# Attention scores of a decoder layer: from three bf16 parts in 64-row halves to two float32r parts in 32-row strips

**Profiler page.** How to read it: one execution, slowest core, us unless ns; L and a number is a source line. 1 busy time by engine, 2 the same in 40 slices (tenths; PEclk the granted TensorE clock), 3 DMA queues, 4 the chain that set the end, 5 groups by cost and what they waited for, 6 DMA issues and landing times.

```text
span 201.9 us, 4269 instructions
## 1 busy us (share of the span) xinstructions
PE 188.9 (94%) x1422; PEld 120.4 (60%) x1422; DVE 150.8 (75%) x276; ACT 137.5 (68%) x263; POOL 95.3 (47%) x169
## 2 busy tenths in 40 slices
PE   2999999899999899899999999999999999999991
PEld 1775565588846332244298654378276544999990
DVE  7754999999599988989716999975988346433783
ACT  3368788779977973878967286798667993760600
POOL 8202755984753006132448042347822623697632
PEclk9999999999999957999999999999999999999998
DMA  4647792159750000000539000000000000000011
GB/s 134 185 143 190 154 206 80 36 117 218 199 94 0 5 0 2 1 5 4 131 70 187 14 1 2 0 5 0 5 28 2 28 4 2 5 26 15 14 52 52
DMA packets 15285, 12.18 MB, mean 60 GB/s; under 512 B 5936, under 2 KB 14368, under 8 KB 14976
## 3 DMA queue, kind: packets, MB, share of 16 engines
q1 hardware_dynamic: 15264, 11.91, 24.8%
HBM read 7.76 MB, written 4.00 MB: 58 GB/s over the span
## 4 chain that ended last, share of the span: by engine, by line
PE 82%; DVE 8%; ACT 4%; issue 2%; DMA 1%; POOL 0%; POOLq 0%; DVEq 0%
PE pair L951 15%; PE pair L988 12%; PE pair L1002 8%; PE pair L938 8%; PE pair L916 7%; PE pair L759 7%; DVE maxes L1143 5%; PE pair L1012 4%; PE pair L973 3%; PE pair L789 3%; PE pair L823 3%; ACT probs L709 3%; PE pair L798 2%; PE pair L885 2%; PE pair L898 2%
## 5 line engine op out<-in xcount | busy, mean ns | idle before, releaser
L1143 DVE TENSOR_REDUCE maxes<-pair 128x4 f32<-128x1024 f32 x64 | 76.0, 1216 | 11.4 <-PE pair L916 11.0
L709 ACT ACTIVATE probs<-pair 128x1024 f32<-128x1024 f32 x64 | 62.7, 1026 | 13.7 <-PE pair L938 13.5
L951 PE MATMUL pair<-probs,V 128*32 128x512 f32 x256 | 33.5, 616 | 0.3 <-ACT probs L709 0.3
L916 PE MATMUL pair<-KT,QT 48*128 48x256 bf16 x256 | 24.5, 280 | 1.2 <-ACT probs L709 0.7
L938 PE MATMUL pair<-QT,KT 50*128 50x512 bf16 x128 | 23.6, 395 | 1.4 <-ACT probs L709 0.8
L916 PEld LDWEIGHTS pair<-KT,QT 48*128 48x128 bf16 x256 | 9.8, 95 | 18.8 <-issue 16.2
L988 PE MATMUL pair<-x_hi,up_hi 128*128 128x256 f32 x64 | 18.7, 292 | 0.0
L988 PE MATMUL pair<-x_lo,up_hi 128*128 128x256 f32 x64 | 17.9, 279 | 0.0
L988 PE MATMUL pair<-x_hi,up_lo 128*128 128x256 f32 x64 | 17.8, 279 | 0.0
L745 ACT ACTIVATE y_hi<-pair,upbias 128x256 fp32r<-128x256 f32 x32 | 13.4, 491 | 6.3 <-PE pair L1012 6.0
L1002 PE MATMUL pair<-dn_hi,y_hi 128*128 128x256 f32 x64 | 17.6, 308 | 0.0
(11 more groups left out here) (147 smaller groups left out, 388.7 us busy)
## 6 DMA issues: line engine op xcount, KB each, us to landing
QT<-q_scratch SPq DMA_DIRECT2D x6, 384.0 KB, 5.8
q_scratch<-q_parts SPq DMA_DIRECT2D x6, 192.0 KB, 3.2
xs<-in_x SPq DMA_DIRECT2D x4, 256.0 KB, 2.9
early<-in_L_ffn_w_up_q SPq DMA_DIRECT2D x1, 1024.0 KB, 6.3
early<-in_L_ffn_w_down_q SPq DMA_DIRECT2D x1, 1024.0 KB, 7.8
out<-xT SPq DMA_DIRECT2D x8, 128.0 KB, 1.7
q_scratch<-q_parts SPq DMA_DIRECT2D x6, 128.0 KB, 2.7
KT<-k_scratch SPq DMA_DIRECT2D x6, 96.0 KB, 2.3
```

The costliest lines, as they stand in the source:

```text
L709: act.activation(probs[:, at:at + 2].rearrange("p h c -> p (h c)"), pairs[lead[stage, n] // 2][:, :], ACT.Exp, scale=SCALE)\
L916: last = pe.matmul(pair[:, (hh * 2 + k) * S:(hh * 2 + k + 1) * S], QT[rows, b % QRING, 2 * q + j, 2 * gp + k, t * P:(t + 1) * P], KT[rows, ...
L951: last = pe.matmul(ps[strip:strip + VC, :], V[:, b, kt, 4 * hh + 2 * q + j, :], probs[:, (h % RING) * 4 + 2 * j + hh], start=part == 0, st ...
L1143: dve.tensor_reduce(maxes[:, u % 2, :, j, 2 * gp:2 * gp + 2], pair.rearrange("p (h k t) -> p h k t", h=HH, k=2), X, ALU.max)\
```

**Old kernel.**

- median of 3 runs: 202.03 us (201.6 to 204.35)
- span of the profiled execution: 201.9 us
- TensorE matmul busy: 188.9 us (94%)
- TensorE weight loads (overlap the matmuls): 120.4 us
- VectorE busy: 150.8 us (75%)
- ScalarE busy: 137.5 us (68%)
- GpSimd busy: 95.3 us (47%)
- share of TensorE in the chain that ended last: 82%

**Task.**

```python
q = x @ Wq.T; k = x @ Wk.T; v = x @ Wv.T              # 32 query heads, 8 key heads, 8 numbers per head
scores = jnp.einsum('bsqhd,bthd->bqhst', qh, kh) * scale   # (4 batches, 4, 8 heads, 256, 256), in fp32
probs = jax.nn.softmax(scores, axis=-1)
a_dot = jnp.einsum('bqhst,bthd->bsqhd', probs, vh)
# then: + elu(q) @ memory / norm, layer norm, cross-attention, layer norm, 4-bit FFN with LoRA, layer norm
```

**Modification.** q and k are split into two float32r parts instead of three bf16 ones. Three products are kept (high with high, low with high, high with low), so a head needs three terms of 8 rows: 24 rows, and 26 with the two rows of the maximum. Such a head lies in one of four 32-row strips of the array, `strip_rows(q, hh, ...)`. The two strips of a unit depend on its parity q, so one unit uses rows 0 to 63, the next one 64 to 127. Number and widths of the `max` and `exp` matmuls stay (256 of 256 columns, 128 of 512), but their operands are float32r with 24 or 26 rows.

`qsel` goes from 8 groups of three matmuls to 4 of two, `ksel` from 2 groups of six to one of four, with the copies behind them. The ScalarE copy `qmid`, the VectorE step `qlow` and two of four steps of each split of k go. Scratch and tiles have as many bytes as before; a fetch takes eight DMAs of 24 rows instead of four of 48. The maxima are transposed in fp32. The lists keep their order, without the entries that went; each `max` is written as two consecutive parts.

```diff
-    HH, HL = 2, 4
-    Q_TERMS = (slice(2, 5), slice(0, 6, 5), slice(1, 2))
-    K_TERMS = (slice(0, 3), slice(4, 6), slice(3, 4))
-    Q_SLOTS = ((2, 3, 4), (0, 5), (1,))
-    K_SLOTS = ((0, 1, 2), (4, 5), (3,))
-    TERMS = 6
-    HALF = 64
+    HH, HQ, HJ = 2, 2, 2
+    Q_TERMS = (slice(0, 2), slice(2, 3))
+    K_TERMS = (slice(0, 3, 2), slice(1, 2))
+    Q_SLOTS = ((0, 1), (2,))
+    K_SLOTS = ((0, 2), (1,))
+    PARTS_QK = 2
+    TERMS = 3
+    STRIP = 32
...
-    q_scratch = nc.dram_tensor("q_scratch", [B, TERMS, KV, G, S], bf16, kind="Internal").ap()
-    k_scratch = nc.dram_tensor("k_scratch", [B, TERMS, KV, S], bf16, kind="Internal").ap()
+    q_scratch = nc.dram_tensor("q_scratch", [B, TERMS, KV, G, S], fp32, kind="Internal").ap()
+    k_scratch = nc.dram_tensor("k_scratch", [B, TERMS, KV, S], fp32, kind="Internal").ap()
...
+        def strip_rows(q, hh, first, count):
+
+            at = STRIP * (HH * q + hh) + first
+            return slice(at, at + count)
...
-        QT = sb("QT", [P, QRING, HL, G, S], bf16)
-        KT = sb("KT", [P, QRING, HL, S], bf16)
-        k_pattern = sb("k_pattern", [MROWS, S], bf16)
+        QT = sb("QT", [P, QRING, HJ, G, S], fp32r)
+        KT = sb("KT", [P, QRING, HJ, S], fp32r)
+        k_pattern = sb("k_pattern", [MROWS, S], fp32)
...
-        k_parts = sb("k_parts", [KV, 3, S], bf16)
-        rest = sb("rest", [P, CC * S], fp32)
+        k_parts = sb("k_parts", [KV, PARTS_QK, S], fp32r)
         sigma = sb("sigma", [P, CC, S], fp32)
-        q_parts = sb("q_parts", [P, 2, 3, CC, S], bf16)
+        q_parts = sb("q_parts", [P, 2, PARTS_QK, CC, S], fp32r)
...
-        max_parts = sb("max_parts", [P, 2, P], bf16)
-        max_rows = sb("max_rows", [MCOLS, MSLOTS, P], bf16)
+        max_parts = sb("max_parts", [P, 2, P], fp32)
+        max_rows = sb("max_rows", [MCOLS, MSLOTS, P], fp32r)
...
-                    for part, ready in enumerate((sems["q_high"], sems["q_mid"], sems["q_low"])):
+                    for part, ready in enumerate((sems["q_high"], sems["q_low"])):
...
-                    sp.wait_ge(k_written[b], 16 * 3)
-                    for hh in range(HH):
-                        src = k_scratch[b].rearrange("n (d h l) t -> h (n d) (l t)", h=HH, l=HL)[hh]
-                        sp.dma_start(KT[HALF * hh:HALF * hh + ROWS, b % QRING].rearrange("p l t -> p (l t)"), src)\
-                            .then_inc(qk_loaded[b], 16)
-                    sp.wait_ge(q_written[b], 16 * 6)
-                    for hh in range(HH):
-                        src = q_scratch[b].rearrange("n (d h l) g s -> h (n d) (l g s)", h=HH, l=HL)[hh]
-                        sp.dma_start(QT[HALF * hh:HALF * hh + ROWS, b % QRING].rearrange("p l g s -> p (l g s)"), src)\
-                            .then_inc(qk_loaded[b], 16)
+                    sp.wait_ge(k_written[b], 16 * PARTS_QK)
+                    for q in range(HQ):
+                        for hh in range(HH):
+                            rows = strip_rows(q, hh, 0, ROWS)
+                            src = k_scratch[b].rearrange("n (d h q j) t -> h q (n d) (j t)", h=HH, q=HQ, j=HJ)[hh, q]
+                            sp.dma_start(KT[rows, b % QRING].rearrange("p j t -> p (j t)").bitcast(fp32), src)\
+                                .then_inc(qk_loaded[b], 16)
+                    sp.wait_ge(q_written[b], 16 * 2 * PARTS_QK)
+                    for q in range(HQ):
+                        for hh in range(HH):
+                            rows = strip_rows(q, hh, 0, ROWS)
+                            src = q_scratch[b].rearrange("n (d h q j) g s -> h q (n d) (j g s)", h=HH, q=HQ, j=HJ)[hh, q]
+                            sp.dma_start(QT[rows, b % QRING].rearrange("p j g s -> p (j g s)").bitcast(fp32), src)\
+                                .then_inc(qk_loaded[b], 16)
...
                     pool.tensor_copy(k_parts[:, 0], kf).then_inc(sems["k_split"], 1)
-                    pool.wait_ge(sems["k_split"], 3 * (n - 1) + 1)
-                    step(pool.tensor_tensor(k_spare[:, :], kf, k_parts[:, 0], ALU.subtract))
-                    pool.tensor_copy(k_parts[:, 1], k_spare[:, :]).then_inc(sems["k_split"], 1)
-                    pool.wait_ge(sems["k_split"], 3 * (n - 1) + 2)
-                    pool.tensor_tensor(k_parts[:, 2], k_spare[:, :], k_parts[:, 1], ALU.subtract)\
+                    pool.wait_ge(sems["k_split"], PARTS_QK * (n - 1) + 1)
+                    pool.tensor_tensor(k_parts[:, 1], kf, k_parts[:, 0].bitcast(fp32), ALU.subtract)\
                         .then_inc(sems["k_split"], 1)
...
-                if stage == "qmid":
-                    act.wait_ge(sems["q_rest"], n + 1)
-                    act.activation(q_parts[:, n % 2, 1].rearrange("p c t -> p (c t)"), rest[:, :], ACT.Copy)\
-                        .then_inc(sems["q_mid"], 1)
...
                 if stage == "ksel":
-                    ps = in_bank(act, stage, n).rearrange("p (j t) -> p j t", j=2)
-                    for hh in range(HH):
-                        rows = slice(HALF * hh, HALF * hh + ROWS)
-                        act.activation(KT[rows, 0, 2 * n:2 * n + 2], ps[rows], ACT.Copy)\
-                            .then_inc(sems["ksel_ready"], 1)
+                    ps = in_bank(act, stage, n)
+                    act.activation(KT[:, 0].rearrange("p j t -> p (j t)"), ps, ACT.Copy)\
+                        .then_inc(sems["ksel_ready"], 1)
                 if stage == "qsel":
-                    q, j, gp = n // 4, n // 2 % 2, n % 2
-                    ps = in_bank(act, stage, n)
-                    act.activation(QT[:, 0, 2 * q + j, 2 * gp:2 * gp + 2].rearrange("p g s -> p (g s)"), ps, ACT.Copy)\
+                    j, gp = divmod(n, 2)
+                    ps = in_bank(act, stage, n)
+                    act.activation(QT[:, 0, j, 2 * gp:2 * gp + 2].rearrange("p g s -> p (g s)"), ps, ACT.Copy)\
...
-                    for j in range(2):
-                        for k in range(3):
-                            last = pe.matmul(ps[:, j * S:(j + 1) * S], selk[:, k, 2 * n + j, :], k_parts[:, k, :],
-                                             start=k == 0, stop=k == 2)
+                    for j in range(HJ):
+                        for k in range(PARTS_QK):
+                            last = pe.matmul(ps[:, j * S:(j + 1) * S], selk[:, k, j, :], k_parts[:, k, :],
+                                             start=k == 0, stop=k == PARTS_QK - 1)
                     last.then_inc(full_at, 1)
                 if stage == "qsel":
-                    q, j, gp = n // 4, n // 2 % 2, n % 2
+                    j, gp = divmod(n, 2)
+                    pe.wait_ge(sems["q_high"], 1)
                     pe.wait_ge(sems["q_low"], 1)
-                    pe.wait_ge(sems["q_mid"], 1)
                     pe.wait_ge(sems["sel_ready"], 24)
                     ps, full_at = claim(stage, n)
-                    for k in range(3):
-                        last = pe.matmul(ps, selq[:, k, gp, 2 * q + j, :],
-                                         q_parts[:, 0, k].rearrange("p c s -> p (c s)"), start=k == 0, stop=k == 2)
+                    for k in range(PARTS_QK):
+                        last = pe.matmul(ps, selq[:, k, gp, j, :], q_parts[:, 0, k].rearrange("p c s -> p (c s)"),
+                                         start=k == 0, stop=k == PARTS_QK - 1)
...
+                    ps, full_at = claim(stage, n, part == 0)
                     pair = pairs[lead[stage, n] // 2]
-                    for k in range(2):
-                        for hh in range(HH):
-                            rows = slice(HALF * hh, HALF * hh + ROWS)
-                            last = pe.matmul(pair[:, (hh * 2 + k) * S:(hh * 2 + k + 1) * S],
-                                             QT[rows, b % QRING, 2 * q + j, 2 * gp + k, t * P:(t + 1) * P],
-                                             KT[rows, b % QRING, 2 * q + j], start=True, stop=True)
-                    last.then_inc(full_at, 1)
+                    for hh in range(HH):
+                        rows = strip_rows(q, hh, 0, ROWS)
+                        last = pe.matmul(pair[:, (hh * 2 + part) * S:(hh * 2 + part + 1) * S],
+                                         QT[rows, b % QRING, j, 2 * gp + part, t * P:(t + 1) * P],
+                                         KT[rows, b % QRING, j], start=True, stop=True)
+                    if part == 1:
+                        last.then_inc(full_at, 1)
                 if stage == "maxT":
                     pe.wait_ge(*split_of(n))
                     ps, full_at = claim(stage, n)
-                    pe.transpose(ps.bitcast(bf16)[:, 0:P], max_parts[:, n % 2, :], identb[:, :]).then_inc(full_at, 1)
+                    turn(ps[:, 0:P], max_parts[:, n % 2, :]).then_inc(full_at, 1)
...
-                        rows = slice(HALF * hh, HALF * hh + ROWS + MROWS)
+                        rows = strip_rows(q, hh, 0, ROWS + MROWS)
```

(79 more changed lines are left out.)

159 lines of the change are left out of this document (93 added, 66 removed).

**Predicted.** The prediction took TensorE to bound the stage where scores and FFN interleave, with the first 40 us hanging on the way from q to the first maxima. Sum: 202.0 - 4.5 (head) - about 0.5 = 197 us, range 191.5 to 207.

**After the run.** The kernel now needs 3.7% more time.

The changed kernel takes 209.42 us (median of 4 runs, 208.54 to 210.87), the kernel before 202.92 us beside it (4 runs, 201.60 to 204.35): ratio 1.0368, 95% interval 1.0266 to 1.0469. I had predicted 197 us, 191.5 to 207.

A forecast was written before the change was run, and what follows sets the result against it.

The forecast's parts named there:

- Little changes in the scores, since loads into different strips overlap: Score matmuls: loads into different strips overlap as streams do, a max stays near 0.25 to 0.30 us; about 0.5 us less.
- The prediction's own rows, 95 against 188 ns a load: Profile rows on TensorE weight loads: 95 ns for 128 bf16 columns, 188 for 128 fp32 columns.
- The other side of the forecast: Score loads of different strips run one after another: max 0.47 us instead of 0.30, end 206.5 us; slower by over 2%: 0.22.
- The head: 4.5 us less: First 40 us, from q to first maxima: fewer selections, copies and splits, less fp32 transposes, save about 4.5 us.
- the forecast's largest saving: At the head, 512-column selection matmuls in the chain fall from 21 to eight in all, taking some 3.6 us from TensorE.

**Why the prediction was wrong.**

The main cause: the float32r weight load of a score group cannot be hidden when the group stands behind a matmul over all 128 rows of the array, and all 60 places where a run of score groups begins are such places. In the kernel before, with nothing but the score operands turned from bf16 to float32r, the time rose from 204.14 to 210.56 us; the whole change took it from 202.92 to 209.42. In the traces TensorE's time in score matmuls, from start to start, rose from 38.1 to 44.8 us.

**Little changes in the scores, since loads into different strips overlap.** This is the step that failed: the prediction put the scores at 0.5 us less, and they took 6.6 us more. That the loads overlap is true: in a kernel of matmuls alone float32r groups ran back to back as fast as bf16 groups (0.427 us a group at half clock), and four strips at twice the rate of two. But I took the distance from group to group among its like for the group's cost. A group behind 128-row matmuls took 0.43 instead of 0.32 us, because its load begins only when those are over, and a float32r load is longer: its record 191 ns instead of 95, and what is exposed of it grows by 0.83 ns a column, 0.107 us for 128. With 60 entries, 26 of them into `exp` groups, for whose loads the forecast had no term of their own, that is 60 x 0.11 = 6.6 us. The prediction's own rows, 95 against 188 ns a load, had the price; I lacked the count of entries. The Trainium skill, "TensorE: Matmul & The Clock Gate", sections "LDWEIGHTS (loading the stationary operand)" and "Weight-path perf modes", says that a load's time goes by columns and not rows, and that the fast load is not used for fp32. By both, the trace agrees: 24 rows took 191 ns, 128 rows 196, bf16 95.

**The other side of the forecast** (loads of different strips one after the other, 0.47 us a group, 206.5 us) came nearer, by luck: from a mechanism that these traces contradict. In the changed kernel two groups in a row took 0.72 us, not 0.94.

**The head: 4.5 us less.** Mechanism right, size wrong. The selection matmuls of q and k, the forecast's largest saving, shrank from 6.7 to 3.0 us of TensorE's time, but the first scores came only 2.3 us earlier, since VectorE's work ahead of the memory matmuls (0.64 us of waiting) took over, and by the third unit of scores 1.0 us was left. ScalarE, in order, now reached its copy of the LoRA weights before they had landed and waited 1.6 us. With the stores of the operands' constant rows, which stand ahead of these weights in the DMA queue, moved behind them, and the scores read as bf16, the lead was 3.4 us at the first scores and 2.3 us at the end: 201.93 us, at a mean clock of 0.98 at which the kernel before takes 203.5 to 205.3. With bf16 reading alone it had been 204.00 us.

**The clock was no term of the sum.** The profile before showed half clock near 75 us; in the profiled execution of the change it lasts longer and comes again near 137 us, 3.3 us more of missing clock. The sum that should have stood there, each term from start times in the two traces: +6.6 for the scores, +0.8 for the fp32 transposes of the maxima, -3.8 for the selections, +0.4 for idle time, +3.3 for the clock (a little of it lies inside the first term): about +7, measured +7.2 in the profiled spans. The clock is not the origin, though: with float32r operands in the kernel before, one execution at full clock still took 208.46 us, against 201.0 to 202.4. Its price here is partly chance (207 to 209 us of span in four executions). Why it drops was not found: with score matmuls issued twice to fill TensorE's waits ahead of it the mean clock was 0.970 to 0.978 at best, no better than the change's.

**What could not be had back.** With score groups moved forward in the list to have 47 instead of 60 entries, the kernel took 235.95 us: the groups were not ready, TensorE stood in its in-order queue, and the clock fell to half for most of 75 to 105 us. Swapping the two strips of a unit in every second tile of queries, so that neighbours lie in opposite strips, and moving the constant stores took the change to 206.57 us, no further. No version beat the kernel before beyond its interval; the closest, 201.93 us, reads the scores as bf16 and loses their low bits.

**What to carry to other kernels.**

Price a small matmul by where it stands: its weight load is hidden behind its like, and was exposed here at the first one after a matmul over all 128 rows. So count these entries before changing the type of a stationary operand, and multiply them by the difference of the loads. When work ahead of a queue is shortened, ask which transfer the next engine in order then waits for, and move what is not urgent out of that transfer's way. Do not pull work forward in an in-order queue because it would be cheaper there, unless its inputs are known to be ready.

**What was new about the hardware.**

- The exposed part of a load goes by its columns: at half clock 64 columns took 0.108 us less than 128, that is 0.83 ns a column at full clock. The number of rows hardly mattered for the load's record (191 ns at 24 rows, 196 at 128).
- Four row strips of float32r matmuls run at once: at half clock four matmuls of 256 columns in 0.213 us, the time from one 128-row matmul of 256 columns to the next. The Trainium skill, "TensorE: Matmul & The Clock Gate", section "Measured speedup vs the span model", gives 3.07 times for four row strips (of 512 columns); here, in a steady stream, it was twice the rate of two strips, with starts 0.007 us apart.
- Between strips there is no entry to pay: groups in strips 0-1 and 2-3 in turn ran at the rate of four strips (seen at half clock).
- The granted clock differs between executions of one kernel: the kernel before took about 201.3 us at 1.00 and about 204 us with one stretch at half clock, and one of its executions took 234.72 us at a mean of 0.76. In an execution of another version TensorE was busy for 14.82 of 15 us, and a stretch at half clock still began in them and filled most of the next 15.
